# Query stage of a fused graph layer: VectorE inverts a tile's denominators at the end of a step instead of at the start of the next, and splits the quotients before the mixed part is added

## What was changed

VectorE's loop of the query stage alone. `invert` of tile `s - 5` at the head of step `s` becomes `invert` of tile `s - 4` inside step `s`, ahead of the routing's pieces and of `split_x`. `row` is cut in two: the part up to the base stays in its place, and the part that waits for `mix`, adds it and takes the moments (`finish`) goes behind `split_phi`. The instructions are the same and as many.

```diff
                 nc.vector.tensor_tensor(x1[:, place_of(r), 0:D], xs[:, s, :], ac[:, s, 0:D], ALU.add).then_inc(based, 1)
+
+            def finish(r):
+                s, n = r % 2, OWNER[r]
                 dve.wait_ge(based, r + 1)
                 dve.wait_ge(mixed, r + 1)
                 nc.vector.tensor_tensor(x1[:, place_of(r), 0:D], x1[:, place_of(r), 0:D], pm[:, :], ALU.add).then_inc(finished, 1)
...
             for s in range(STEPS):
-                if tile(s, QUOT) is not None:
-                    invert(s - QUOT)
                 if chunk(s, 0) is not None:
                     argue(s)
                 if tile(s, QUOT) is not None:
...
                     row(s - MIX)
                 if tile(s, QUOT) is not None:
                     split_phi(s - QUOT)
+                if tile(s, MIX) is not None:
+                    finish(s - MIX)
+                if tile(s, TOTAL) is not None:
+                    invert(s - TOTAL)
                 if lot(s, LIFT) is not None:
                     choose(lot(s, LIFT), 0)
                 if lot(s, COUNT) is not None:
```

## What the kernel has to compute

```python
Q = heads(x @ Wq) * scale
Q_phi = _positive_random_feature_map(Q, omega_q)     # exp(min(Q @ omega, 50)) * exp(-|Q|^2 / 2), floored
QKV = einsum('bhsm,bhmd->bhsd', Q_phi, KV)
QK_ones = einsum('bhsm,bhm->bhs', Q_phi, K_ones)     # the denominator, one number per row and head
attn = QKV / QK_ones[..., None]
x = x + graph_attention + attn @ Wo                  # "base", then the "mixed" part
logits = layernorm(x) @ router_w                     # then top 2, slots by a running count
```

## The kernel as it stood

| | |
|---|---|
| median time of 3 runs | 2997.21 us (2992.86 to 2999.93) |
| the profiled execution, its own time | 2999.76 us |
| its span in the trace | 2998.1 us |
| mean granted TensorE clock | 0.934 of full speed |
| busy over the span | PE 82%, PEld 64%, DVE 57%, POOL 40%, ACT 32% |
| query stage, first projection to last `mix` | 1898.0 to about 2436 us |
| us 1950 to 2350, four windows of 100 us: PE busy | 96.27, 94.53, 94.79, 96.08 us |
| the same windows: DVE busy | 68.17, 68.82, 70.09, 71.38 us |
| us 2350 to 2440 (90 us): PE, DVE busy, granted clock | 76.29, 61.07 us, 0.90 |

### One profiled run, no edit

The page is one execution under the profiler, slowest core; times in us unless marked ns, Lnnn a source line. Parts: engine busy times, 40 slices in busy tenths (PEclk is TensorE's granted clock), DMA queues, the critical chain, the costliest instruction groups (busy, mean ns, idle before and its releaser), DMA issues. The chain is left out here.

```text
span 2998.1 us, 37651 instructions
## 1 busy us (share of the span) xinstructions
PE 2446.6 (82%) x12088; PEld 1903.8 (64%) x12088; DVE 1706.2 (57%) x3132; ACT 969.8 (32%) x1841; POOL 1191.2 (40%) x1145
## 2 busy tenths in 40 slices
PE   1888378888888888885599999799999956888887
PEld 0666355555665555563498988477777745666665
DVE  5655267777777777775222232466766753554454
ACT  1333011111111111110233332343444316666665
POOL 1333477777777777770000000001112242444444
PEclk9999689999999999997799999899999968999999
DMA  6577588888888888881645320233344446787776
GB/s 233 196 250 249 167 249 260 257 257 263 263 258 260 256 257 264 259 251 41 206 135 148 101 81 1 75 117 129 124 156 160 146 151 159 155 173 150 149 159 99
DMA packets 262623, 544.54 MB, mean 182 GB/s; under 512 B 47087, under 2 KB 79471, under 8 KB 262452
## 3 DMA queue, kind: packets, MB, share of 16 engines
q0 software_dynamic: 103312, 316.04, 39.6%
q1 hardware_dynamic: 159140, 226.40, 23.1%
HBM read 351.22 MB, written 191.25 MB: 181 GB/s over the span
## 5 line engine op out<-in xcount | busy, mean ns | idle before, releaser
L733 POOL DMA_INDIRECT ea_rows<-vtab,ea_ix x784 | 762.3, 972 | 238.9 <-issue 234.0
L917 PE MATMUL ea_pn<-ea_rows,ea_hot 128*97 128x264 f32 x1568 | 513.0, 410 | 143.5 <-DVE ea_rows L807 137.3
L918 PE MATMUL ea_px<-ea_rows,ea_hot 128*97 128x264 f32 x1568 | 502.5, 404 | 0.0
L807 DVE TENSOR_TENSOR ea_rows<-ea_rows,ea_pb 128x2048 f32<-128x2048 f32 x196 | 445.6, 2273 | 1.7
L917 PEld LDWEIGHTS ea_pn<-ea_rows,ea_hot 128*97 128x97 f32 x1568 | 259.0, 172 | 256.7 <-DVE ea_rows L807 168.2
L918 PEld LDWEIGHTS ea_px<-ea_rows,ea_hot 128*97 128x97 f32 x1568 | 271.0, 173 | 102.6 <-issue 16.2
L1965 POOL DMA_INDIRECT out_dram<-ex_y,ex_to x128 | 210.7, 1646 | 303.6 <-DVE ex_y L2066 274.8
L1516 POOL DMA_INDIRECT xe<-qr_x,qr_at x98 | 102.3, 1044 | 480.0 <-DVE qr_at L1746 452.6
L861 ACT ACTIVATE ea_sums<-ea_pn 97x264 f32<-97x264 f32 x196 | 76.5, 390 | 609.2 <-PE ea_px L918 609.0
L491 PE MATMUL pn_pV<-c_wval,pn_xT 128*128 128x264 f32 x784 | 197.6, 409 | 37.0 <-ACT pn_xT L342 37.0
L2099 PE MATMUL ex_ph<-ex_xTs,ex_w1s 128*128 128x512 f32 x768 | 194.3, 403 | 15.7 <-DVE ex_y L2066 14.2
(11 more groups left out here) (319 smaller groups left out, 3894.2 us busy)
## 6 DMA issues: line engine op xcount, KB each, us to landing
acc<-ea_sums SPq DMA_DIRECT2D x196, 198.0 KB
xe<-ks_blank POOLq DMA_DIRECT2D x8, 4144.0 KB
ex_x<-xe SPq DMA_DIRECT2D x32, 1036.0 KB, 5.2
acc<-pn_blank SPq DMA_DIRECT2D x7, 1848.0 KB
qr_ac<-acc SPq DMA_DIRECT2D x49, 264.0 KB
vtab<-pn_v SPq DMA_DIRECT2D x49, 260.0 KB, 3.5
pn_x<-in_x SPq DMA_DIRECT2D x49, 256.0 KB, 5.0
xnT<-pn_xT SPq DMA_DIRECT2D x49, 256.0 KB, 4.6
```

Source lines behind the costliest of these rows:

```text
L733: pool.indirect_dma_start(out=rows[:, q, t, 0:VW], out_offset=None, in_=dram["vtab"], in_offset=bass.IndirectOffsetOnAxis(ap=ix[:, q, t:t ...
L807: nc.vector.tensor_tensor(part, part, bc(weight.unsqueeze(3), [P, GT, H, HF]), ALU.mult).then_inc(scaled, 1)
L917: nc.tensor.matmul(pn[g % 2][0:WR + 1, 0:VH], hot[:, g % 2, s, :], rows[:, q, t, 0:VH], start=(s == 0), stop=(s == GT - 1))
L918: last = nc.tensor.matmul(px[g % 2][0:WR + 1, 0:VH], hot[:, g % 2, s, :], rows[:, q, t, VH:AW], start=(s == 0), stop=(s == GT - 1))
```

## Forecast, written ahead of the run

TensorE, 95 to 96% busy in mid query stage, was taken as the bound, lacking mostly one wait. Savings of 25, some 5 and 3 us make 33, less 6 leaves 27: 2997 - 27 = 2970 us, 8 in 10 between 2961 and 2983.

## Timing with the edit

Run time went down by 1.1%.

The kernel with the change takes 2964.34 us (median of 4 runs, 2962.14 to 2968.41) beside 2997.97 us before (4 runs, 2992.86 to 2999.93). The ratio is 0.9892, 95% interval 0.9874 to 0.991: 33.6 us less by the medians. The span of its profiled execution is 2960.4 us, 37.7 us under that of before, and the mean granted clock 0.942 where it was 0.934.

The account below looks back on a forecast made before the run.

Parts of the forecast that it names:

- the wait ahead of the products that spread the reciprocals: Query stage, TensorE waiting for ScalarE's widening, which waits for VectorE's reciprocal: 29.9 us in 14 times, mostly removable by reordering.
- 33 us of gross gain: Query stage: saving from routing steps, steps with the input split alone and the tail, before 6 us taken off.
- The steps with routing and an input split: Query stage: six steps, each costing 4.4 us in wait and slower mix, would save 6 x 4.1 = 25 us.
- The forecast's count of one slow mix for each: Routing steps: the mix behind each gap was taken as 4.58 us instead of 3.00, adding 1.58 us per step.
- the 0.3 us of wait that it left in each: Routing steps: about 0.3 us of wait stays, as ScalarE must finish its own input split before it widens.
- The steps with the input split alone: Query stage: five steps without routing, each costing 1.07 us, would save some 5 us.
- The drained tail: End of the query stage, where the reciprocal stands behind the count: 3 us saved.
- The 6 us taken off for waits that come up elsewhere: Query stage: 6 us lost again, as the features' argument starts behind the routing and the clock may not come back whole.
- The danger named: End of each step: VectorE stops for TensorE's mix; 0.9 us in each of 49 steps, 44 us, would give 3008 us.

## Review

### Why the prediction was right, and where its terms were off

The forecast was 2970 us, with a range of 2961 to 2983 us; measured were 2964.34 us, beside 2997.97 us before. The main cause is shown. VectorE works in program order, and its reciprocal of a tile's denominators, 128x8, 0.20 us, stood behind an input split of 2.29 us and the routing's pieces, though its sums had been there for 7.8 us. ScalarE's widening (128x512) waited for it, and TensorE, the busiest engine of the stage, for the widening: 29.9 us. With the reciprocal alone moved this wait is 4.4 us, the kernel takes 0.9921 of the time before, and the query stage of 584.2 us takes 555.8 us (552.8 us with the whole change). With the other half alone, the quotients' split that no longer waits for the mix, the time is 1.0002 of before and the stage takes 583.9 us. The Trainium skill, PSUM — Partial Sum Buffer, section "Engine vs sequencer instructions", states that the queues of ScalarE, VectorE and GpSimd are strict FIFO; the traces agree, as the same instructions in another order move the wait with them. The Trainium skill, Perfetto Trace Analysis, section "Optimizing Scalar/DVE Operations", says that where an engine isn't saturated but makes another one wait, smaller instructions may let work end sooner; here VectorE was busy 68 to 71% in the middle of the stage and caused the wait, and the order alone removed most of it, with no instruction cut.

Step by step:

- That the wait ahead of the products that spread the reciprocals could be taken away almost whole was right. 33 us of gross gain were forecast, and 25.7 us of wait and 8.9 us of slow mixes (the products of the quotients with the folded matrix) went away.
- The steps with routing and an input split, six at 4.1 us, put at 25 us: before, the six of them had waits of 2.66, 2.84, 2.84, 2.83, 2.83 and 3.32 us and five slow mixes (four of 4.57 to 4.59 us against 3.00, one of 4.94). That is 17.3 + 8.3 = 25.6 us; after, only the last of them still had 0.90 us and a mix of 4.36 us, 2.3 us together. So 23.3 us came of it. The forecast's count of one slow mix for each was one too many, and the 0.3 us of wait that it left in each did not appear in the middle of the stage.
- The steps with the input split alone, put at 5 us: 1.86 us and four of 1.07 to 1.09 us, 6.2 us in all.
- The drained tail, where the pipeline runs out of features to compute, put at 3 us, was too small. The wait behind the count fell from 3.84 to 0.81 us, the mix behind it from 5.23 to 4.34 us, the next from 4.08 to 3.01 us, and the wait for the quotients' low part from 1.1 to 0.2 us: 5.9 us. The slow mixes were the part left out.
- The 6 us taken off for waits that come up elsewhere: 5.2 us came up, at the prefix product, which waits for VectorE's running count, and not at the features' argument, where the forecast had put it; nor did the clock fail to come back in the middle of the stage, where it was granted at 1.00. That the size of this term fits is luck.
- 23.3 + 6.2 + 5.9 - 5.2 = 30.2 us, and 1.4 us from shorter spreading products, is 31.6 us for a stage that lost 31.4 us. The forecast of 27 us was low by 4 to 5 us: 2.9 us of it in the tail, 1.2 us in the steps with the input split, 1.4 us in the spreading products, which it did not count, and 0.8 us in the term above, against 1.7 us too much in the routing steps.
- The danger named, that VectorE stops at the end of a step until TensorE has mixed and summed and that this reaches TensorE (3008 us), did not come: in the undisturbed step TensorE was busy without a gap both before and after, and after the change VectorE still waited 84.2 us for the features between 1960 and 2355 us. It has the time.

The medians say 33.6 us and the two stages 31.4 us. The difference of 2.2 us is smaller than the scatter between executions, and the runs do not say whether any of it is the change's.

Which of the pieces ahead of the reciprocal cost the time is settled for the larger one. With the input split alone put back ahead of the reciprocal the kernel took 0.9979 of the time before, and its stage 583.5 us, close to the old 584.2 us. With the routing alone put back it took 0.9921, and its stage 569.2 us. What the routing's place costs is not settled: 16.4 us by the stage of one execution, 9 us by the ratios of the run times (0.9921 beside 0.9892 for the whole change), whose intervals overlap. In a routing step in the middle of the stage it is mostly hidden (a wait of 0.63 us), as ScalarE is at its square root and its own input split at that time, which the widening has to wait for in any order. In the step behind, where the count stands ahead of the reciprocal, the wait is 1.35 us, and in the tail, where there is no input split, the waits are 9.6 us instead of 4.2 us. Of the 16.4 us, 7.9 us came up before the tail's waits and 8.5 us from there on.

### What to carry to other kernels

In a software pipeline, look for the shortest instruction in the chain that the bounding engine waits for, and see in the timeline what stands ahead of it on its own engine and how long its inputs have been ready; a 0.20 us instruction behind 2.29 us of work that nobody waits for yet cost 24 us (by the run times) to 28 us (by the stage) here, over 49 steps. Take the next limit from the same timeline (here ScalarE's own input split, then the count) before putting a number on the gain. Pieces that stand ahead of the same instruction can hide behind one another: the waits in the middle of the stage were 19.1 us with the input split ahead, 8.1 us with the routing ahead and 20.2 us with both. So price a piece by what stays on the path when it alone is gone, and measure it in run times as well as in one trace, as here the two differed by 7 us.

### What the runs showed of the hardware that was not expected

A gap of TensorE has a second cost, and not every time. Before, four of five waits of 2.66 to 2.84 us in the middle of the stage were followed by a mix of 4.57 to 4.59 us instead of 3.01 us, with the granted clock at 0.89 in stretches of 15 us around three of them and some matmuls of 0.77 us where the median is 0.39 us, the lower of the two levels (1.2 instead of 2.4 GHz); the fifth, of 2.66 us, was followed by a mix of 3.01 us. In the kernel whose quotients' split alone was put ahead of the wait for the mix it was the other way about: the wait of 2.66 us and three of 2.83 us were followed by mixes of 4.59 to 4.60 us, and a fourth of 2.83 us by 3.01 us. With the input split ahead of the reciprocal five waits of 2.59 us were followed by 4.58, 4.59, 3.01, 4.17 and 4.56 us, in steps of the same work. After the waits of 1.07 to 1.09 us in the middle of the stage no mix was slow, but in the drained tail after the change, where TensorE has more gaps, a wait of 0.90 us was followed by a mix of 4.36 us, and two of 0.81 and 1.07 us in one step by a mix of 4.34 us. So the mean price of a gap of 2.66 to 2.84 us before was its own length and about half as much again (14.0 us of waits, 6.3 us of slow mixes), and a single one can't be priced exactly. For this alone the stage of one kernel can differ by some 1.6 us for each such gap between executions (an estimate from 4.59 - 3.01 us).
